# Expert gates read from rows on all partitions, and a shorter last chunk

## The reference, cut to the part the change acts on

All 2256 tokens (1024 of images, 1232 of text) go through 16 experts and a shared one; only three experts per token have a gate that isn't zero.

## Time and profile before

| what | before |
|---|---|
| median of the runs | 634.77 us |
| the profiled execution, its time | 632.25 us |
| its span in the trace | 630.2 us |
| TensorE busy over the span | 553.0 us (88%) |
| VectorE / GpSimd / ScalarE busy | 417.6 / 325.6 / 283.2 us |
| stretch 440 to 460 us: TensorE, VectorE busy | 19.22, 17.14 us |
| stretch 460 to 480 us: TensorE, VectorE busy | 18.44, 14.05 us |
| stretch 540 to 560 us: TensorE, VectorE, ScalarE, GpSimd busy | 20.00, 12.82, 10.42, 11.47 us |
| the same stretch: products begun, granted clock | 116, 1.00 |

### The profile page before, as it was taken

The page is one execution under the profiler, slowest core; times in us unless marked ns, Lnnn a source line. Parts: engine busy times, 40 slices in busy tenths (PEclk is TensorE's granted clock), DMA queues, the critical chain, the costliest instruction groups (busy, mean ns, idle before and its releaser), DMA issues.

```text
span 630.2 us, 13978 instructions
## 1 busy us (share of the span) xinstructions
PE 553.0 (88%) x4892; PEld 450.2 (71%) x4892; DVE 417.6 (66%) x1143; ACT 283.2 (45%) x545; POOL 325.6 (52%) x350
## 2 busy tenths in 40 slices
PE   0589799997989899997959899957999999999996
PEld 0367577774867667775724576756989999999995
DVE  3767666684777757676682389875885666666663
ACT  3234353444435354444422466643555555555543
POOL 6566142932558243851550639854545555555553
PEclk9999899997999989998988999965999999999999
DMA  8100001000100001000010012100000000000000
GB/s 261 68 14 3 3 6 45 12 0 4 31 15 12 0 4 46 0 0 0 0 50 1 0 28 89 52 2 0 1 2 15 0 15 1 12 0 12 0 14 12
DMA packets 12037, 13.10 MB, mean 21 GB/s; under 512 B 2418, under 2 KB 10050, under 8 KB 11875
## 3 DMA queue, kind: packets, MB, share of 16 engines
q1 hardware_dynamic: 10242, 10.64, 5.7%
q10 hardware_dynamic: 1440, 1.40, 0.7%
q0 software_dynamic: 320, 0.63, 0.3%
HBM read 11.48 MB, written 1.18 MB: 20 GB/s over the span
## 4 chain that ended last, share of the span: by engine, by line
PE 67%; DVE 11%; issue 9%; POOL 8%; ACT 3%; POOLq 0%; DMA 0%; SPq 0%; DVEq 0%; ACTq 0%
PE ps L1344 8%; PE ps L1346 8%; PE ps L1345 8%; PE ps L1241 6%; PE ps L1210 5%; PE ps L475 5%; PE ps L502 3%; PE ps L519 3%; POOL k_exp L659 3%; PE ps L1372 2%; PE ps L493 2%; DVE x_norm L695 2%; POOL rstd L704 2%; PE ps L710 2%; PE ps L723 2%
## 5 line engine op out<-in xcount | busy, mean ns | idle before, releaser
L913 POOL TENSOR_TENSOR hg_lo<-qT,hg_hi 128x384 fp32r<-128x384 f32 x102 | 103.7, 1017 | 81.8 <-ACT hg_hi L1100 79.9
L659 POOL TENSOR_TENSOR k_exp<-kT,const 128x512 f32<-128x512 f32 x80 | 83.8, 1066 | 73.4 <-ACT kT L978 29.2
L1764 DVE TENSOR_TENSOR qT<-qT,ps 128x384 f32<-128x384 f32 x102 | 56.5, 554 | 55.1 <-ACT qT L1092 30.2
L1092 ACT ACTIVATE qT<-ps 128x384 f32<-128x384 f32 x102 | 50.1, 492 | 82.3 <-PE ps L1346 82.3
L1344 PE MATMUL ps<-h_hi,w_lo 128*128 (+1 forms) x204 | 70.6, 346 | 0.0
L1346 PE MATMUL ps<-h_lo,w_hi 128*128 (+1 forms) x204 | 69.5, 341 | 0.0
L1345 PE MATMUL ps<-h_hi,w_hi 128*128 (+1 forms) x204 | 69.3, 340 | 0.0
L591 ACT ACTIVATE probsT<-ps 128x512 f32<-128x512 f32 (+2 forms) x58 | 37.4, 645 | 59.3 <-PE ps L502 49.1
L702 POOL TENSOR_TENSOR veps<-mv,eps_t 128x3 f32<-128x3 f32 (+2 forms) x36 | 7.6, 210 | 106.8 <-DVE mv L688 106.7
L710 PE MATMUL ps<-const,x_norm 128*128 128x128 f32 x120 | 24.2, 329 | 42.7 <-DVE x_norm L695 41.8
L1774 DVE TENSOR_TENSOR qT<-qT,ps 128x384 f32<-128x384 f32 x96 | 53.2, 555 | 10.4 <-PE ps L1372 1.3
(11 more groups left out here) (198 smaller groups left out, 1246.5 us busy)
## 6 DMA issues: line engine op xcount, KB each, us to landing
w_stage<-in_w_exp SPq DMA_DIRECT2D x17, 192.0 KB, 2.5
w_t<-in_w SPq DMA_DIRECT2D x8, 256.0 KB, 2.7
out_tokens<-x_tok SPq DMA_DIRECT2D x6, 192.0 KB, 2.1
patches<-in_patches SPq DMA_DIRECT2D x1, 1024.0 KB, 9.8
w_qkv_t<-in_w_qkv SPq DMA_DIRECT2D x4, 192.0 KB, 2.3
row<-in_row SPq DMA_DIRECT2D x4, 192.0 KB, 3.2
x_norm<-in_pos SPq DMA_DIRECT2D x1, 576.0 KB, 9.8
masks<-in_masks SPq DMA_DIRECT2D x1, 348.5 KB, 6.2
```

Source lines behind the costliest of these rows:

```text
L659: nc.gpsimd.tensor_tensor(kview(b), kT[:, col:col + MAIN].unsqueeze(1).broadcast_to([P, NH, MAIN]), head_mask.unsqueeze(2).broadcast_to([P ...
L913: nc.gpsimd.tensor_tensor(hg_lo[:, r % 2, :], hg_t[:, r % 2, :], hg_hi[:, r % 2, :].bitcast(F32), ALU.subtract).then_inc(hglo_sb, 1)
L1764: nc.vector.tensor_tensor((hg_t if shared else su_t)[:, r % 2, :], silu_t[:, r % 2, :], ps[:, 2 + r % 2, 0:CHUNK], ALU.mult).then_inc(su_s ...
```

```diff
+LAST_CHUNK = T0 + TXT_TOKENS - (CHUNKS - 1) * CHUNK
+GATE_STEPS = {9: 1, 10: 3, 14: 2, 15: 4, 16: 5}
+RING = 8
+def columns(c):
+    return LAST_CHUNK if isinstance(c, int) and c == ROUNDS - 1 else CHUNK
...
+            def send_gate(n, e):
+                sp.wait_ge(hg_sb, n * (E + 1) + (e - RING + 2) if e >= RING else (n - 1) * (E + 1) + (e + RING + 2))
+                cols = slice((n - 1) * CHUNK, n * CHUNK) if isinstance(n, int) else bass.ds(n * CHUNK - CHUNK, CHUNK)
+                sp.dma_start(gate_ring[e % RING], gate_dram[e:e + 1, cols].broadcast_to([P, CHUNK])
+                             ).then_inc(s_ring[e % RING], 16)
...
+            def keep_gates(n):
+                s = slice((n - 1) * CHUNK, n * CHUNK)
+                act.wait_ge(gT_sb, GATE_ORDER.index(n) + 2)
+                act.dma_start(gate_dram[:, s], gate_rows[:, s]).then_inc(s_grow_first if n == 1 else s_grow, 16)
...
                     if r >= 2:
-                        pe.wait_ge(su_sb, c * ROUND + (r - 1))
-                    split_product(ps[:, 2 + r % 2, 0:CHUNK], 1, e, h_hi[:, tok], h_lo[:, tok]).then_inc(up_psum, 1)
+                        pe.wait_ge(hg_sb, c * ROUND + (r - 1))
+                    split_product(ps[:, 2 + r % 2, 0:n], 1, e, h_hi[:, tok], h_lo[:, tok]).then_inc(up_psum, 1)
...
-                    if e < E:
+                    if first and 1 <= r <= E:
                         if r >= 2:
                             pe.wait_ge(hg_sb, c * ROUND + (r - 1))
-                        nc.tensor.matmul(ps[:, 4 + r % 2, 0:CHUNK], select[:, e, :], gateT[:, tok],
+                        nc.tensor.matmul(ps[:, 4 + r % 2, 0:n], select[:, e, :], gateT[:, tok],
                                          start=True, stop=True).then_inc(gb_psum, 1)
...
                 if stage == 7:
+                    m = slice(0, CHUNK_TILES)
                     link(nc.vector.tensor_copy(gates[:, m, 0:E], aff[:, m]))
...
             def expert_dve(c, r):
+                n = columns(c)
                 if taken(c, r):
-                    dve.wait_ge(up_psum, c * ROUND + (r + 1))
                     dve.wait_ge(silu_sb, c * ROUND + (r + 1))
                     shared = r % (E + 1) == 0
-                    if shared and r >= 2:
+                    factor = silu_t
+                    if not shared:
+                        q = r // (E + 1) * E + r % (E + 1) - 1 - E
+                        if q < 0:
+                            dve.wait_ge(gb_psum, r)
+                            gate = ps[:, 4 + r % 2, 0:CHUNK]
+                        else:
+                            dve.wait_ge(s_ring[q % RING], c * (16 * (2 * E // RING)) + 16 * (q // RING + 1))
+                            gate = gate_ring[q % RING]
+                        factor = su_t
+                        nc.vector.tensor_tensor(su_t[:, r % 2, 0:n], silu_t[:, r % 2, 0:n], gate[:, 0:n], ALU.mult
+                                                ).then_inc(su_sb, 1)
+                        dve.wait_ge(su_sb, c * ROUND + (r + 1))
+                    dve.wait_ge(up_psum, c * ROUND + (r + 1))
+                    if r >= 2:
                         dve.wait_ge(hglo_sb, c * ROUND + (r - 1))
-                    nc.vector.tensor_tensor((hg_t if shared else su_t)[:, r % 2, :], silu_t[:, r % 2, :],
-                                            ps[:, 2 + r % 2, 0:CHUNK], ALU.mult).then_inc(su_sb, 1)
+                    last = nc.vector.tensor_tensor(hg_t[:, r % 2, 0:n], factor[:, r % 2, 0:n],
+                                                   ps[:, 2 + r % 2, 0:n], ALU.mult)
+                    last.then_inc(su_sb if shared else hg_sb, 1)
                     if shared:
                         dve.wait_ge(su_sb, c * ROUND + (r + 1))
                         nc.vector.memset(wait_carrier[:], 0.0).then_inc(hg_sb, 1)
-                    else:
...
-                        nc.vector.tensor_tensor(hg_t[:, r % 2, :], su_t[:, r % 2, :],
-                                                ps[:, 4 + r % 2, 0:CHUNK], ALU.mult).then_inc(hg_sb, 1)
```

More of the change, by code:

```diff
@@ L80 @@
 LATE_BANKS = {3: 3, 4: 4, 5: 5}
-ROUTE_STEPS = {**{r: [(1, r - 1)] for r in range(1, 9)}, 9: [(2, 0)], 10: [(2, 1)], 11: [(2, 2), (2, 3)], 12: [(2, 4)],
-               13: [(2, 5), (2, 6)], 14: [(2, 7)]}
-GATE_STEPS = {10: 1, 12: 2, 15: 3, 16: 4, 17: 5}
+ROUTE_STEPS = {**{r: [(1, r - 1)] for r in range(1, 8)}, 8: [(2, 0)], 9: [(2, 1)], 10: [(2, 2), (2, 3)], 11: [(2, 4)],
+               12: [(2, 5), (2, 6)]}
+GATE_STEPS = {9: 1, 10: 3, 14: 2, 15: 4, 16: 5}
+GATE_ORDER = list(GATE_STEPS.values())
+RING = 8
 TXT_SPARE = {9: (8, 2, 2), 10: (10, 2, 2)}
@@ L291, in build @@
         place = sb("place", [P, TILES, 8], U32)
+        gate_rows = v_all[:].rearrange("p b d -> p (b d)")[0:E, 0:(CHUNKS - 1) * CHUNK]
+        gate_dram = nc.dram_tensor("gate_rows", (E, (CHUNKS - 1) * CHUNK), F32, kind="Internal").ap()
+        after_probs = probsT[:].rearrange("p a b k -> p (a b k)")
+        in_ctx = COLS // CHUNK
+        gate_ring = [ctxT[:, k * CHUNK:(k + 1) * CHUNK] if k < in_ctx else
+                     after_probs[:, (k - in_ctx) * CHUNK:(k - in_ctx + 1) * CHUNK] for k in range(RING)]
         slots = qT[:].rearrange("p (k s t) -> p k s t", k=3, s=2)
@@ L361, in build @@
         hglo_sb = sem("hglo_sb")
+        s_grow, s_grow_first = sem("s_grow"), sem("s_grow_first")
+        s_ring = [sem(f"s_ring{k}") for k in range(RING)]
         s_wqkv, s_wo, s_w1, s_w2 = sem("s_wqkv"), sem("s_wo"), sem("s_w1"), sem("s_w2")
@@ L777, in _, with store_chunk @@
                              ).then_inc(s_expert[e % STAGE], 16)
[L778 to L781, removed]
+            def send_gate(n, e):
[3 more added lines that the diff above has]
+                             ).then_inc(s_ring[e % RING], 16)
+            def store_chunk(n):
+                sp.wait_ge(final_sb, n + 2)
+                sp.dma_start(out[n * CHUNK:(n + 1) * CHUNK, :].rearrange("(t p) d -> p t d", p=P),
+                             x_tok[:, n * CHUNK_TILES:(n + 1) * CHUNK_TILES, :]).then_inc(s_out, 16)
+            for n in range(1, CHUNKS):
+                if n == 1:
+                    sp.wait_ge(s_grow_first, 16)
+                if n == 2:
+                    sp.wait_ge(s_grow, 16 * (CHUNKS - 2))
+                for e in range(E):
+                    send_gate(n, e)
+                    if e == 12:
+                        store_chunk(n - 1)
+            store_chunk(CHUNKS - 1)
             sp.wait_ge(s_out, 16 * CHUNKS)
@@ L881, in _ @@
                     pool.wait_ge(scores_psum, LAYERS * N_TXT + JOINT_UNITS.index(("tail", 1)) + 1)
-                    nc.gpsimd.memset(gateT[:].bitcast(F32), 0.0).then_inc(s_zero, 1)
+                    nc.gpsimd.memset(gateT[:, 0:CHUNK].bitcast(F32), 0.0).then_inc(s_zero, 1)
                 if b == 13:
@@ L912, in low_part @@
                         pool.wait_ge(d_psum, c * ROUND + (r - 1))
-                    nc.gpsimd.tensor_tensor(hg_lo[:, r % 2, :], hg_t[:, r % 2, :], hg_hi[:, r % 2, :].bitcast(F32),
+                    n = columns(c)
+                    nc.gpsimd.tensor_tensor(hg_lo[:, r % 2, 0:n], hg_t[:, r % 2, 0:n], hg_hi[:, r % 2, 0:n].bitcast(F32),
                                             ALU.subtract).then_inc(hglo_sb, 1)
@@ L1081, in _, with take_first_gates, take_gates @@
             nc.scalar.activation(table_carrier[:], eps_t[0:1, 0:1], ACT.Silu)
[L1082 to L1085, removed]
+            def take_first_gates():
+                act.wait_ge(gT_psum, 1)
+                nc.scalar.activation(gateT[0:2 * E, 0:CHUNK], ps[0:2 * E, GATE_BANK, 0:CHUNK], ACT.Copy
+                                     ).then_inc(gT_sb, 1)
+            def take_gates(n):
+                act.wait_ge(gT_psum, GATE_ORDER.index(n) + 2)
+                nc.scalar.activation(gate_rows[:, (n - 1) * CHUNK:n * CHUNK], ps[0:E, GATE_BANK, 0:CHUNK], ACT.Copy
+                                     ).then_inc(gT_sb, 1)
+            def keep_gates(n):
+                s = slice((n - 1) * CHUNK, n * CHUNK)
+                act.wait_ge(gT_sb, GATE_ORDER.index(n) + 2)
+                act.dma_start(gate_dram[:, s], gate_rows[:, s]).then_inc(s_grow_first if n == 1 else s_grow, 16)
             def expert_act(c, r):
+                n = columns(c)
                 if taken(c, r):
@@ L1091, in expert_act @@
                         act.wait_ge(su_sb, c * ROUND + (r - 1))
-                    nc.scalar.activation(silu_t[:, r % 2, :], ps[:, r % 2, 0:CHUNK], ACT.Silu).then_inc(silu_sb, 1)
+                    nc.scalar.activation(silu_t[:, r % 2, 0:n], ps[:, r % 2, 0:n], ACT.Silu).then_inc(silu_sb, 1)
                     if isinstance(c, int) and c == 0 and r == 1:
-                        take_gates(0)
+                        take_first_gates()
                 if r >= 1 and taken(c, r - 1):
@@ L1099, in expert_act @@
                         act.wait_ge(d_psum, c * ROUND + (j - 1))
```

(36 more changed lines are left out.)

## The result

The changed kernel takes 626.25 us (median of 4 runs, 625.83 to 626.71), the kernel before beside it 633.94 us (632.06 to 635.05): a ratio of 0.9882, 95% interval 0.9854 to 0.991. It is 7.7 us faster. The profiled execution of after took 626.71 us with a span of 624.9 us, that of before 632.25 us with 630.2 us, so the two traces show 5.3 us of it. The profiled execution of before was one of its quicker ones: its mean granted clock was 0.958, that of thirteen later executions of it 0.949 to 0.955. The other 2.4 us can't be placed by the traces.

A forecast was written before the change was run, and what follows sets the result against it. A loop of waits across engines, 3.41 to 3.59 us per two steps, was taken to bind. Chunks 1 to 4 (+0.7 us), the last chunk (2.2 to 3.6 less) and chunk 0 (0.5 less) gave about -2.7: 632.2 us, range 626.5 to 639.

The forecast's parts named there:

- the ring: Expert stage: Silu, high part, low part, down product, back to the Silu two steps on; 3.41 us for two steps.
- the 14 us: Expert stage: by TensorE alone, nine products for ten in 80 steps would save some 14 us; little of it was expected.
- hold it up by as much as that in every two steps: Expert stage: the gate multiply overlaps GpSimd's low part by 0.18 us, so two steps take 3.41 to 3.59 us.
- its price from one row of chunk 0: A 128x128 VectorE multiply with both inputs in SBUF ran 0.99 us and ended only behind GpSimd's low part.
- that allowance: Chunks 1 to 4, 68 steps: a step of 1.71 to 1.80 us gives -2.4 to +3.7 us, the middle +0.7.
- The last chunk: Last chunk: shorter operations bring a step of 1.53 to 1.61 us, 2.2 to 3.6 us less.
- Chunk 0: Chunk 0: less routing work on VectorE may save 0.5 us.
- the transfers of the gates: Expert stage: the gates' transfers have some eight steps of lead and were charged nothing.
- The sum: Whole kernel: the chunks' terms add up to about -2.7 us, for a forecast of 632.2 us.
- The terms without contention: Whole kernel: the most favourable ends, -2.4 us in chunks 1 to 4, -3.6 in the last chunk, -0.5 in chunk 0.

## Why the prediction was right on the ring, and too slow in its sum

The kernel got faster by 7.7 us (633.94 to 626.25 us); forecast were 632.2 us and 626.5 to 639. The direction was right, and the time lies just below the range.

The main cause of the outcome: taking one of ten products from a step freed 0.17 us of TensorE, and a ring of waits over two steps took most of it back. Silu, high part, low part, down product and the next gate-side product follow each other, and they take 3.40 us for two steps. The step fell from 1.75 us only to 1.70, and the chunk, with its transposes, from 30.02 to 29.29 us. It was shown by shortening one member: with GpSimd's low part over two thirds of the columns (0.74 us for 1.02) the changed kernel took 616.65 us and a step 1.57 us, just what nine products need. The same edit on the kernel before gave 632.25 us against 633.99. So TensorE set the step before, and the ring sets it after. In the traces chunks 1 to 4 give 2.9 us and the last chunk 3.6, of which 2.4 are from its shorter columns.

- That little of the 14 us would be had, because of this ring: right, and right in size. It was worked out as 3.41 us from the trace of before; pairs of steps in the trace of after take 3.38 to 3.45 us, away from the chunks' ends.
- That VectorE's gate multiply, with both inputs in SBUF, would overlap the low part by 0.18 us and hold it up by as much as that in every two steps: this is the step that failed, by its size. With the new order of multiplies the overlap is 0.11 us or less in 57 of 67 steps, and there the low part takes 1.01 or 1.02 us, no longer than before. In the other ten the overlap is 0.19 to 0.21 us, and the low part takes 1.06 to 1.08: the hold-up is real, but some 0.05 us, a quarter of the overlap. With the multiply reading PSUM instead, the ten long ones were gone, the two steps still took 3.40 us, and the kernel 628.03 us.
- The forecast had taken its price from one row of chunk 0, where the GpSimd operation began first, the VectorE one 0.33 us behind it, and the VectorE one ended last. Here the multiply begins first. The Trainium skill, "SBUF — State Buffer", section "Who interferes with whom", says that a VectorE instruction with two SBUF inputs contends with a GpSimd one that reads SBUF; the row in chunk 0 agrees (0.99 us for a 128x128 operation, where another took 0.28), and so do the ten long low parts, while the 57 with less overlap don't show it.
- Half of that allowance was charged, 0.09 us in each two steps: +0.7 us forecast for chunks 1 to 4, -2.9 us measured in the traces. Without it the forecast's own terms give -2.4. Most of the rest is in the step before the change, taken as 1.74 us from a single one, where two took 3.50.
- The last chunk: a step of 1.53 to 1.61 us and 2.2 to 3.6 us less were forecast; two steps take 3.09 us there, and 3.6 us less were measured, the end of the span without contention. With its columns put back to 384 the kernel took 628.77 us, so the shorter columns alone are worth 2.5 us by the medians.
- Chunk 0: 0.5 us less was forecast; its end came 1.2 us later in the trace of after. TensorE's clock rose some 5 us later there (0.50 granted in 440 to 445 us, 0.97 before). That this is due to the change isn't shown: the run with the last chunk at full width has the same code up to there, and was granted 0.91.
- That the transfers of the gates cost nothing: right. They take 0.43 to 0.54 of the DMA engines and 3.1 us to land at the median, but no wait of VectorE for them is seen.
- The sum: 634.77 less 2.7 is 632.1, not 632.2, and the kernel before, measured beside the changed one, took 633.94 us, 0.8 less than the forecast counted from.

The terms without contention, -2.4, -3.6 and -0.5, give -6.5 us, within 1.2 us of the measured medians' -7.7. That is in part luck, as chunk 0 went the other way: the traces show 5.3 us. The other 2.4 us lie in the spread of the kernel before (632.06 to 635.05 us), and no run places them.

## What to carry to other kernels

When an engine is busy throughout, look for the ring that closes just below it before you take work from it: a chain of operations across engines, each waiting for the one before it, that comes back to its own start some steps on. Add up every operation of it, in the order in which each engine's queue runs them. The smaller of the two gains is the one to expect, and after the change a shorter low part was worth more (9.6 us) than the 80 products taken away. A step of the old kernel that already lacks the work to be taken away is a test of the ring ahead of the change: here the shared expert's step, with nine products, took 1.64 to 1.66 us and two steps around it 3.40 to 3.43, not the 1.57 us of TensorE alone. Charge contention only for the overlap and the order of starts that the new timeline will have: one row where the other engine came first, with a longer overlap, gave no price for the case at hand.

## What the runs showed of the hardware that was not expected

A VectorE multiply of 0.56 us with both inputs in SBUF lengthens a GpSimd subtraction that reads two SBUF tiles by less than they overlap. Where the subtraction began 0.45 us or more into the multiply (overlap up to 0.11 us) it took 1.01 or 1.02 us, as with a multiply that reads PSUM (1.025 us at most). Where it began 0.35 to 0.37 us into it (overlap 0.19 to 0.21 us) it took 1.06 to 1.08 us, while with the multiply reading PSUM an overlap of 0.19 us left it at 1.01. In chunk 0 of the kernel before, one subtraction took 1.17 us: a VectorE operation from SBUF of 0.29 us began with it, and the next, of the same shape as one that took 0.28 us, took 0.99 us, from 0.33 us behind the subtraction's start to 0.15 us behind its end.

TensorE's product rate isn't seen to suffer from a stream into SBUF: the shorter low part let 116 or 117 products begin in 20 us beside 115 to 133 GB/s, as many as before beside 11 GB/s or less.
